# Frequency attention and a mixture of experts: transform and head spreading with 128 rows, y projected by group

### What does this kernel compute?

```python
def _L0_attn_ref(query, Wq, bq, Wk, bk, Wv, bv, Wo, bo):      # 16 heads of 8, L = 1024, F = 513 frequencies
    q, k, v = proj(query, Wq, bq), proj(query, Wk, bk), proj(query, Wv, bv)
    q_freq, k_freq, v_freq = (jnp.fft.rfft(t, axis=2) for t in (q, k, v))
    q_energy = jnp.abs(q_freq).mean(axis=-1)
    _, idx = jax.lax.top_k(q_energy, 64)
    attn_score = (q_top.real * k_top_freq.real).sum(-1) / (D_HEAD ** 0.5 + eps)    # at the 64 chosen frequencies
    attn = jax.nn.softmax(attn_score, axis=-1)[..., None]
    out_freq = broadcast(q_freq.mean(axis=2))                   # the mean everywhere ...
    out_freq = out_freq.at[bi, hi, idx].set(attn * v_top.real)  # ... and attention at the chosen ones
    return jnp.fft.irfft(out_freq, n=L) @ Wo + bo
def _L0_ffn_ref(x, Wr, br, Wup, bup, Wgate, bgate, Wdown, bdown):   # 4096 tokens, 64 experts, H = 32
    router_scores = softmax(xt @ Wr + br)
    fs = grouped_routing_scores(router_scores)   # sort each expert's column, keep the best groups of 64, normalise
    h = silu(xt @ Wup + bup) * (xt @ Wgate + bgate) * fs[:, :, None]
    return h @ Wdown + fs @ bdown
x = x + ga * attn(layernorm(x) * (1 + ca) + sa)   # sa, ca, ga, sb, cb, gb: silu(c) @ wmod, one row per batch
x = x + gb * ffn(layernorm(x) * (1 + cb) + sb)
```

### Which lines change?

The first half of the transform's table gets 512 columns for the difference term: the alternating row that was a one-row product of its own becomes row 0 of a 128-row table, in the same product as the sine part. The attention weights are split into a rounded part and its rest, stacked as 128 rows, and spread by one product of the rounded type (float32r) in place of a float32 product with 64 rows; the mask of the chosen frequencies is padded with zero rows to 128. The projection takes one group (parity and batch) at a time as soon as its spectrum is there, instead of all batches of a block at once, and its results are moved by ScalarE and VectorE in turn. GpSimd begins to split the experts' weights at the attention weights, no longer after the last group, and adds the output bias; the first inverse block's normalisation waits for the split later in its own course. The router's blocks get PSUM banks of their own, their order on all engines changes, all four inverse blocks come before the first router product, and the router's bias becomes a 128-row product (its other rows are zero).

```diff
-    fwd = fwd.reshape(FOLDS, P, 2 * HALF).transpose(1, 0, 2)
+    fwd = fwd.reshape(FOLDS, P, 2 * HALF)
+    alternate = np.zeros((P, NRE[0]))
+    alternate[0] = np.arange(NRE[0]) % 2
+    fwd = np.concatenate([fwd[0][:, 0:NRE[0]], alternate, fwd[0][:, NRE[0]:], fwd[1]], axis=1)
...
+            c[BH + row, S_EXP + b * P + ch] = 1.0
...
-        logit_bank = (bank[6], bank[2], bank[3], bank[6])
-        turn_bank = (bank[7], bank[5])
+        logit_bank = (bank[6], bank[7], bank[2], bank[3])
...
+
+        def in_bank(g, b):
+
+            return bank[(0 if g == AH - 1 else 4) + b // 2]
+
+        def wait_y(eng, i):
+
+            eng.wait_ge((y_act, y_dve)[i % 2], i // 2 + 1)
...
-            pool.wait_ge(ore_ready, 2 * B)
+            pool.wait_ge(attn_ready, 1)
             split(0, w_raw[0][:, :, :], wup_hi[:, :, :], wup_lo[:, :, :])
+            wait_y(pool, 0)
+            nc.gpsimd.tensor_tensor(yf[0:1, 0, :], yf[0:1, 0, :], bol[:, :], ALU.add).then_inc(y_fixed, 1)
             split(1, w_raw[1][:, :, :], wgate_hi[:, :, :], wgate_lo[:, :, :])
...
+            for i in range(6):
+                imaginary(i)
+            keep_y(0)
+            keep_y(2)
+            imaginary(6)
+            imaginary(7)
+            keep_y(4)
+            keep_y(6)
...
-                for b in range(2):
-                    nc.scalar.activation(batch(h2t, g, b),
-                                         bank[4][:, 2 * P * b:2 * P * (b + 1)].rearrange("p (s q) -> p s q", s=2),
+                for b in range(B if g < 2 else 2):
+                    part = slice(2 * P * (b % 2), 2 * P * (b % 2 + 1))
+                    nc.scalar.activation(batch(h2t, g, b), in_bank(g, b)[:, part].rearrange("p (s q) -> p s q", s=2),
                                          ACT.Identity, scale=camod[:, 1, b:b + 1],
                                          bias=mods[:, 3, b:b + 1]).then_inc(h2_act, 1)
...
             modulate(1)
-            exponents(0)
-            load_table(ACT.Sqrt)
             normalise(FOLDS + 3, lns, (3, 3 + AH))
             modulate(2)
             load_table(ACT.Exp)
+            exponents(0)
             modulate(3)
             exponents(1)
+            exponents(2)
+            exponents(3)
             keep_probs(0)
-            exponents(2)
             keep_probs(1)
-            exponents(3)
...
-            v.tensor_scalar(attn[:, :], attn[:, :], hstat[:, 3:4], None, ALU.mult).then_inc(attn_ready, 1)
+            link(v.tensor_scalar(weights[0:BH, :], attn[:, :], hstat[:, 3:4], None, ALU.mult))
+            v.scalar_tensor_tensor(out=weights[BH:P, :], in0=attn[:, :], scalar=hstat[:, 3:4],
+                                   in1=weights[0:BH, :].bitcast(F32), op0=ALU.mult,
+                                   op1=ALU.subtract).then_inc(attn_ready, 1)
...
-            for i in range(2 * B):
-                par, b = i // B, i % B
-                n = NRE[par]
-                dve.wait_ge(spread, i + 1)
-                link(v.tensor_tensor(av[:, 0:n], bank[b % 2][:, 0:n],
-                                     vf[:, b, par * NRE[0]:par * NRE[0] + n], ALU.mult))
-                dve.wait_ge(oim_ready, i + 1)
-                v.scalar_tensor_tensor(out=of[:, b, par, 0:n], in0=bank[2 + b % 2][:, par:par + n],
-                                       scalar=qmean[:, 0, b:b + 1], in1=av[:, 0:n],
-                                       op0=ALU.mult, op1=ALU.add).then_inc(ore_ready, 1)
-                dve.wait_ge(ore_ready, i + 1)
-            dve.wait_ge(y_act, 1)
-
-            v.tensor_tensor(yf[0:1, 0, :], yf[0:1, 0, :], bol[:, :], ALU.add).then_inc(y_fixed, 1)
+
+            def keep_y(i):
+
+                dve.wait_ge(y_mm, i + 1)
+                v.tensor_copy(yf[:, i, :], bank[4 + i % 4][:, :]).then_inc(y_dve, 1)
+
+            def real(first):
+
+                if first >= 2:
+                    dve.wait_ge(ore_ready, first)
+                for i in (first, first + 1):
+                    par, b = i // B, i % B
+                    n = NRE[par]
+                    dve.wait_ge(spread, i + 1)
+                    ins = v.tensor_tensor(av[:, i % 2, 0:n], bank[b % 2][:, par:par + n],
+                                          vf[:, b, par * NRE[0]:par * NRE[0] + n], ALU.mult)
+                link(ins)
+                for i in (first, first + 1):
+                    par, b = i // B, i % B
+                    n = NRE[par]
+                    dve.wait_ge(oim_ready, i + 1)
+                    v.scalar_tensor_tensor(out=of[:, b, par, 0:n], in0=bank[2 + b % 2][:, par:par + n],
+                                           scalar=qmean[:, 0, b:b + 1], in1=av[:, i % 2, 0:n],
+                                           op0=ALU.mult, op1=ALU.add).then_inc(ore_ready, 1)
+
+            real(0)
+            real(2)
+            real(4)
+            keep_y(1)
+            keep_y(3)
+            real(6)
+            keep_y(5)
+            keep_y(7)
...
-                if a == 0:
-                    dve.wait_ge(raw_lo, 2)
...
+                if a == 0:
+                    dve.wait_ge(raw_lo, 2)
...
-            block_out(0)
-            block_out(1)
-            modulate(0)
-            block_out(2)
+            for a in range(AH):
+                block_out(a)
+            modulate(2)
             largest(0)
-            modulate(1)
-            block_out(3)
-            modulate(2)
+            modulate(3)
             largest(1)
+            largest(2)
             normalise(0)
-            modulate(3)
-            largest(2)
+            largest(3)
+            normalise(1)
             make_keys(0)
-            normalise(1)
-            largest(3)
+            normalise(2)
             make_keys(1)
-            normalise(2)
             make_keys(2)
             normalise(3)
             make_keys(3)
...
-                for par, parts in enumerate((((0, 0, NRE[0]), (1, NRE[0], QUARTER - 1)),
-                                             ((3, HALF, QUARTER), (2, HALF + QUARTER, QUARTER)))):
+                at = T_AT[c]
+                wide = HALF if c == 0 else QUARTER - 1
+                after = at + NRE[0] + wide
+                for par, parts in enumerate((((0, at, NRE[0], 0), (1, at + NRE[0], wide, HALF - wide)),
+                                             ((3, after, QUARTER, 0), (2, after + QUARTER, QUARTER, QUARTER)))):
                     pe.wait_ge((even_ready, odd_ready)[par], c + 1)
                     if c == 0 and par == 1:
                         pe.wait_ge(ends_ready, 1)
                     for b in range(B):
                         if c == 0 and b == B - 1:
                             pe.wait_ge(mod_read, 1)
-                        for k, (x_, at, n) in enumerate(parts):
-                            out_ = bank[2 * b + par][:, at % HALF:at % HALF + n]
-                            last = mm(out_, quad[:, x_, c, D * b:D * (b + 1)], tabf_sb[:, c, at:at + n],
-                                      start=(c == 0 and k == 0), stop=(c == FOLDS - 1), skip_group_check=True)
-                        if c == 0 and par == 0:
-                            mm(bank[2 * b][:, 0:NRE[0]], quad[0:1, 1, c, D * b:D * (b + 1)],
-                               rows_sb[0:1, W_ODD:W_ODD + NRE[0]], start=False, stop=False, skip_group_check=True)
+                        for k, (x_, from_, n, to) in enumerate(parts):
+                            last = mm(bank[2 * b + par][:, to:to + n], quad[:, x_, c, D * b:D * (b + 1)],
+                                      tabf_sb[:, from_:from_ + n], start=(c == 0 and k == 0),
+                                      stop=(c == FOLDS - 1), skip_group_check=True)
...
-                n, lo = NRE[par], par * NRE[0]
+                lo = par * NRE[0]
                 if i >= 2:
                     pe.wait_ge(ore_ready, i - 1)
                     pe.wait_ge(oim_ready, i - 1)
-                exp = sel_sb[0:BH, S_EXP + P * b:S_EXP + P * (b + 1)]
-                mm(bank[b % 2][:, 0:n], exp, attn[:, lo:lo + n], start=True, stop=True)
-
-                mm(bank[2 + b % 2][:, 0:NRE[0] + 1], exp_sel[:, P * b:P * (b + 1)],
+                exp = exp_sel[:, P * b:P * (b + 1)]
+                mm(bank[b % 2][:, 0:NRE[0] + 1], exp, weights[:, lo - par:lo - par + NRE[0] + 1], start=True, stop=True)
+
+                mm(bank[2 + b % 2][:, 0:NRE[0] + 1], exp,
                    nsel[:, lo - par:lo - par + NRE[0] + 1], start=True, stop=True).then_inc(spread, 1)
 
             def project_out(i):
 
-                par = i // AH
-                pe.wait_ge(ore_ready, B * (par + 1))
-                pe.wait_ge(oim_ready, B * (par + 1))
-                if i >= 4:
-                    pe.wait_ge(y_act, i - 3)
-                for b in range(B):
-                    last = mm(bank[4 + i % 4][:, D * b:D * (b + 1)], of[:, b, par, P * (i % AH):P * (i % AH + 1)],
+                par, b = i // B, i % B
+                pe.wait_ge(ore_ready, i + 1)
+                pe.wait_ge(oim_ready, i + 1)
```

(134 more changed lines are left out.)

30 lines of the change are left out of this document (12 added, 18 removed).

### What did one profiled run look like?

One profiled execution on the slowest core, in us unless ns is written; L12 is line 12 of the kernel. 1 busy time (PEld: TensorE's weight loads), 2 busy tenths in 40 slices (PEclk: granted clock), 3 DMA queues, 4 the chain that ended last, 5 costly groups with the idle time before them and its releaser, 6 DMA issues.

```text
span 489.9 us, 5187 instructions
## 1 busy us (share of the span) xinstructions
PE 447.2 (91%) x1648; PEld 297.8 (61%) x1648; DVE 400.6 (82%) x779; ACT 265.6 (54%) x405; POOL 259.3 (53%) x122
## 2 busy tenths in 40 slices
PE   2899998999977899999999999997839999899995
PEld 2475456944555677777777777775624656565563
DVE  5976584249853999999999999999999879997782
ACT  4306753312656587777777887775553433452321
POOL 0000220550001389988988898886554675576652
PEclk9999995699955699999999999999978999999999
DMA  9641000000000954444444566730009997893003
GB/s 265 241 157 53 1 0 2 0 0 1 0 3 0 252 202 189 172 173 172 183 189 185 215 258 258 269 118 0 2 1 295 323 316 263 296 348 131 0 1 86
DMA packets 26080, 68.84 MB, mean 141 GB/s; under 512 B 2628, under 2 KB 11460, under 8 KB 25285
## 3 DMA queue, kind: packets, MB, share of 16 engines
q1 hardware_dynamic: 21554, 66.40, 38.0%
q10 hardware_dynamic: 4498, 2.12, 1.5%
HBM read 37.05 MB, written 29.36 MB: 136 GB/s over the span
## 4 chain that ended last, share of the span: by engine, by line
DVE 46%; PE 40%; POOL 5%; issue 4%; ACT 2%; DMA 2%; SPq 0%; DVEq 0%; ACTq 0%; POOLq 0%
PE keys_ps L1623 9%; DVE keys_ps L1099 6%; DVE keys L1103 5%; DVE keys_ps L1100 5%; DVE keys L1102 5%; PE keys_ps L1357 3%; PE keys_ps L1485 3%; PE keys_ps L1617 3%; DVE keys_ps L1081 3%; PE keys_ps L1619 2%; PE keys_ps L1618 2%; DVE keys L1082 2%; PE keys_ps L1341 2%; POOL hid_lo L568 2%; PE wide_ps L1341 2%
## 5 line engine op out<-in xcount | busy, mean ns | idle before, releaser
L552 POOL TENSOR_TENSOR held<-silu,gate 128x1024 f32<-128x1024 f32 x56 | 134.4, 2405 | 32.1 <-ACT gate L745 27.3
L568 POOL TENSOR_TENSOR hid_lo<-hid,hid_hi 128x1024 fp32r<-128x1024 f32 x31 | 73.7, 2380 | 42.3 <-ACT hid_hi L793 42.3
L742 ACT ACTIVATE silu<-wide_ps,cols_sb 128x1024 f32<-128x1024 f32 x64 | 71.5, 1118 | 34.3 <-PE wide_ps L1556 34.3
L745 ACT ACTIVATE gate<-wide_ps,cols_sb 128x1024 f32<-128x1024 f32 x64 | 71.5, 1117 | 17.9 <-PE wide_ps L1556 17.9
L793 ACT ACTIVATE hid_hi<-hid 128x1024 fp32r<-128x1024 f32 x31 | 32.8, 1058 | 71.7 <-DVE hid L1269 67.3
L1623 PE MATMUL keys_ps<-hid,wdown_sb 128*128 128x512 f32 x132 | 64.6, 616 | 7.5 <-DVE hid L1269 7.5
L1269 DVE TENSOR_TENSOR hid<-back,wide_ps 128x1024 f32<-128x1024 f32 x49 | 57.9, 1215 | 10.2 <-issue 9.6
L1554 PE MATMUL wide_ps<-h2hi,wup_hi 128*128 128x512 f32 x128 | 57.6, 450 | 1.3 <-ACT probt L702 1.3
L1554 PE MATMUL wide_ps<-h2hi,wgate_hi 128*128 128x512 f32 x128 | 51.3, 401 | 0.0
L1555 PE MATMUL wide_ps<-h2hi,wup_lo 128*128 128x512 f32 x128 | 51.2, 400 | 0.0
L1556 PE MATMUL wide_ps<-h2lo,wgate_hi 128*128 128x512 f32 x128 | 51.1, 399 | 0.0
(11 more groups left out here) (254 smaller groups left out, 884.3 us busy)
## 6 DMA issues: line engine op xcount, KB each, us to landing
spill<-held SPq DMA_DIRECT2D x52, 512.0 KB, 2.6
back<-spill SPq DMA_DIRECT2D x52, 512.0 KB, 4.9
x_sb<-in_x SPq DMA_DIRECT2D x8, 256.0 KB, 5.5
tabi_sb<-in_tabi SPq DMA_DIRECT2D x1, 2048.0 KB, 10.2
gated<-probt SPq DMA_DIRECT2D x4, 512.0 KB, 7.4
out_y<-res ACTq DMA_DIRECT2D x16, 128.0 KB, 2.0
tabf_sb<-in_tabf SPq DMA_DIRECT2D x2, 512.0 KB, 6.2
w_raw<-in_wup SPq DMA_DIRECT2D x1, 1024.0 KB, 4.7
```

Of the source, the lines that this page charges most:

```text
L552: nc.gpsimd.tensor_tensor(product_at(q).rearrange("p s c -> p (s c)"), silu[:, q % 2], gate[:, q % 2], ALU.mult).then_inc(pair_made, 1)
L568: nc.gpsimd.tensor_tensor(hid_lo[:, j % 2], hid[:, q % RING], hid_hi[:, j % 2].bitcast(F32), ALU.subtract).then_inc(low_made, 1)
L742: nc.scalar.activation(silu[:, q % 2], wide_ps[0][:, :], ACT.Silu, bias=cols_sb[:, V_UP + k:V_UP + k + 1]).then_inc(silu_ready, 1)
L745: nc.scalar.activation(gate[:, q % 2], wide_ps[1][:, :], ACT.Identity, bias=cols_sb[:, V_GATE + k:V_GATE + k + 1]).then_inc(gate_kept, 1)
```

### How fast was the old version?

| what | value |
|---|---|
| time, median of 3 runs | 489.64 us (489.44 to 490.91) |
| time of the profiled execution | 491.69 us |
| span of its trace | 489.9 us |
| mean granted TensorE clock | 0.935 |
| busy: TensorE products / VectorE / ScalarE / GpSimd | 447.2 / 400.6 / 265.6 / 259.3 us |
| chain that ended last: VectorE / TensorE / GpSimd | 46% / 40% / 5% |

### What was expected?

The prediction took VectorE's sort, waiting for the last router keys at 159.83 us, to bound the kernel. Savings of 4.5 + 6 + 3 + 6 = 19.5 us from 489.64 gave 470 us, 8 times in 10 between 463 and 478.

### Faster or slower?

Change in run time: -4.2%.

The new kernel takes 469.51 us (median of 4 executions, 467.26 to 469.68); the kernel before took 489.54 us (4 executions, 488.15 to 490.91). The ratio is 0.958, with a 95% interval from 0.9541 to 0.962. The profiled executions took 491.69 us before and 469.68 us after, 22.0 us apart; the one of before was 2.15 us above its median, so its trace shows some 2 us more than the medians do. One of the four executions of the new kernel, at 467.26 us, had a mean granted clock of 0.970; the other three lie at 469.5 to 469.7 us with 0.958 to 0.962.

A forecast was written before the change was run, and what follows sets the result against it.

The forecast's parts named there:

- The four terms of the forecast: Savings claimed for transform (4.5 us), spreading and projection (6), inverse blocks (3) and router keys (6), 19.5 us together.
- The sort waits for the last keys: After the last router block VectorE's sort leads the waits; the change is worth what it moves the keys at 159.83 us.
- Transform, 4 to 5 us by an earlier fast rate: First transform stretch: fast rate comes earlier without one-row products, saving about 4 to 5 us; under 1 if only merging counts.
- VectorE's folds: In the transform, expected to limit together with the selector's load once the fast rate comes earlier; about 4 to 5 us saved.
- The selector's load: In the transform, expected beside VectorE's folds as the limit once the fast rate comes earlier.
- Spreading and projection, 6 us: Cheaper spreading and projecting by group while VectorE works brings the inverse start about 6 us nearer to the attention weights.
- Inverse blocks end to end, 3 us: Router stage: four inverse blocks run nearly end to end, so the last is read about 3 us earlier relative to the first.
- Router, 6 us since own banks leave ScalarE's exponents in a row: Last inverse block's read to last keys: 29 us with bank waits becomes some 23 us with four exponent runs in a row.
- The way to the other side: 0.50 clock through two inverse blocks adds 14 us; GpSimd's split and late router order take the rest: 492 us; slower 0.04.

### Why was the prediction right?

The main cause: the change brings the last keys of the router, which the rigid sort waits for, 24.58 us forward (159.83 to 135.25 us). Undone or repaired one at a time, about 12 us of this are TensorE at its fast clock where it had run at the slow one (2.93 by the transform's rows, about 3 by the spreading's rows, 6.0 in the router), 6.90 the type of the spreading products, in part by the clock too, and 3.56 the order of the inverse blocks.

470 us were forecast and 469.51 measured; that they agree so closely is luck. The four terms of the forecast (4.5, 6, 3 and 6 us) were too small by 5 us together, and two things that were not forecast took it back: some 2.5 us more in the count, the stage behind the sort in which TensorE adds up VectorE's comparisons, and a traced execution of before that lay 2.15 us above its median.

**The sort waits for the last keys: right.** From the last keys to the first comparison of the count it takes 178.05 us before and 177.94 after, so every microsecond before the keys is passed on.

**Transform, 4 to 5 us by an earlier fast rate: right.** The first sum of energies, the first product behind the transform that adds up magnitudes, starts 4.84 us earlier. With the one-row product put back alone, it started 2.93 us later than in the new kernel, and the other four records of a batch took 2.08 us until the one-row products were through; from 30.97 us on they took 0.95, where the new kernel has the fast rate before 19.8 us. So 2.9 us are due to the rows. As forecast, VectorE's folds then limit: TensorE waits 1.98 us for them until 28.0 us. The selector's load, named beside them, ends no wait of TensorE here. The other 1.9 lie between two traces with the same products in this stretch, most of them since the fast rate came at 34.55 us in one and at 30.97 in the other; why is open. They are nearly as much as the traced execution of before lay above its median. Of the 4.84 us 4.15 are left when the attention weights are made, as VectorE makes their rest in a further instruction of 0.75 us.

**Spreading and projection, 6 us: direction right, size too small, and of two reasons one gains nothing alone.** The stretch from the attention weights to the inverse gained 8.99 us (22.69 to 13.70). The forecast put it down to cheaper spreading and to projecting group by group while VectorE works. With the old float32 spreading and the new order the stretch took 23.87 us: the order alone gains nothing. In the new order, the type of the weights' product is worth 6.90 us (16.97 us with float32r and 64 rows), and 128 rows in place of 64 another 3: the clock is at its slow level for nearly 7 us with 128 rows, some 10 with 64, and some 20 with float32 on 64 (added up from stretches of 5 us). The forecast named the 0.50 clock of this stretch, but had no term for its ending sooner. Whether the new order pays once spreading is cheap was not tried.

**Inverse blocks end to end, 3 us: right.** From the start of the inverse to VectorE's read of its last block it takes 28.92 us, from 32.85. With the router stage's old banks and order put back, it took 32.48 us, so 3.56 of the 3.93 are due to that stage's order.

**Router, 6 us since own banks leave ScalarE's exponents in a row: size near, the picture of the new stage right, the reason for the old one's loss wrong.** From the read of the last inverse block to the last keys it took 7.51 us less (29.10 to 21.59). The new stage runs as forecast: ScalarE makes the four runs of exponents in a row, from 121.95 to 132.1 us with one reading of a block between them, and has no gap in this stretch (length; busy time of PE, PEld, DVE, ACT, POOL; clock; DMA share; GB/s):

```profile
125.00:130.00 5.00, 3.40 (x28) 3.06 (x28) 3.39 (x11) 5.00 (x35) 0.00 (x0) 1.00 0.00 0
```

But the old stage was not slow because its runs stood apart. With the old banks, order and exponents put back, the stretch took 27.89 us. With the same, and four unneeded products in the 3.37 us in which TensorE waited, it took 21.89 us. So 6.0 of the 7.5 us are the clock: after the wait the granted clock was 0.56 and then 0.50, and 16 records of router products took 3.68 us, where with the wait filled it stayed at 1.00 to 135 us and they took 2.00. The forecast read the loss as waits for banks, without looking at the clock of the rows around them. In the new kernel the wait is gone, by own banks and by other products that stand there in the new order; which of the two does it was not tried, but 2.2 of the 3.37 us were a wait for the last block's normalisation, which own banks don't shorten.

What the Trainium skill says in "TensorE: Matmul & The Clock Gate", section "HAM oscillation — how this bites in real kernels", is that idle gaps between groups of products send TensorE back to its slow clock and that the products after the gap then pay for it. The trace of the old router stage agrees, with 3.68 us in place of 2.00 after a wait of 3.37 us.

**The way to the other side did not come.** The forecast's strongest way to a slower kernel was the 0.50 clock lasting through the first two inverse blocks, with GpSimd's split of the weights in VectorE's way. The clock was at 0.52 from 70 to 75 us, 0.79 to 80 and 1.00 from there, so both first inverse blocks ran fast (13.90 us, as before). The split (1.89 and 4.54 us a half) cost VectorE nothing that the trace shows: it was through at 87.8 us, and VectorE's first read of an inverse block, which had waited for it to 104.4 us before, began at 88.38 us, when TensorE delivered. That the split begins earlier, and that VectorE waits for it later in the block, was undone in no run: begun only after the last group (83.2 us in the new kernel), with the 13.4 us that it took before, it would have ended near 96.6 us, by an estimate from these rows, 8 us after that read.

**Not foreseen: some 2.5 us given back in the count.** From the first comparison to the first masked scores it took 26.28 us, 23.77 before. TensorE waits 1.97 us for the first counts and soon runs at half rate, for nearly 7 us (granted clock 0.60 and 0.72 in two stretches of 5 us, 1.00 in the trace of before after a wait of 2.29 us). With six products made twice in that wait the clock stayed at 1.00, the count took 24.03 us, and the kernel 466.59 us (ratio 0.9527 to the kernel before, 0.958 without). It is no fixed cost of the change: in two runs with the same count, with 64 rows or float32 in the spreading, it took 24.38 and 24.35 us.

### What carries over to other kernels?

Where a tail seems bound by banks or by a chain of small instructions, read the clock and the duration of the same product before and after the last wait of TensorE: a wait of 3.4 us here cost 6 us of work at half rate after it, and unneeded products in the wait gave it back without touching banks or order. Products with one row or with 64 rows kept TensorE slow for longer than the same columns with 128 rows, so padding with zero rows can be worth more than it costs. Splitting a stage's gain by undoing one part at a time is needed even when the total is as forecast: here the total hid a wrong reason, a loss, and terms that were too small.

### What did the runs show of the hardware that was not expected?

- In the trace of before the records list a granted clock of 1.00 up to 70 us, yet the transform's four records of a batch took 2.08 us at 18 us and 0.95 at 38 us. There the duration of a product tells the rate, not the clock column.
- The first wait in the count lowered the clock in six traces, at 1.97 to 3.58 us of wait, and not in that of the kernel before, at 2.29 us. The executions of the kernel with the one-row product lie in two pairs, 471.15 and 471.33 us with a mean clock of 0.974 and 0.970, and 474.46 and 474.56 us with 0.955.
- Adding a row of 512 numbers took GpSimd 1.27 us (off the path) and had taken VectorE 0.68.
